# New layouts for the transfers, statistics loads four deep and begun in the output stage, and bf16 parts made per step, in a two-layer image kernel

**Profiler page.** The page is one execution under the profiler, slowest core; times in us unless marked ns, Lnnn a source line. Parts: engine busy times, 40 slices in busy tenths (PEclk is TensorE's granted clock), DMA queues, the critical chain, the costliest instruction groups (busy, mean ns, idle before and its releaser), DMA issues.

```text
span 4841.9 us, 39775 instructions
## 1 busy us (share of the span) xinstructions
PE 3802.2 (79%) x12644; PEld 1643.9 (34%) x12644; DVE 3324.7 (69%) x4760; ACT 1750.5 (36%) x2430; POOL 400.0 (8%) x428
## 2 busy tenths in 40 slices
PE   3346649987889749987889848988798949997887
PEld 2004413322444313332444413333344413432222
DVE  2344439987767638987767746989677726897665
ACT  1453227775111027776111025778011104571000
POOL 0000000001211000000212000000211100002221
PEclk9668879998999879998999978999899979998888
DMA  5883378887989868878888867878888853357888
GB/s 170 320 321 115 90 247 275 267 284 274 334 319 339 304 222 298 281 275 279 325 316 320 335 210 277 288 251 313 296 319 329 328 181 108 111 203 280 334 340 334
DMA packets 361453, 1308.72 MB, mean 270 GB/s; under 512 B 36646, under 2 KB 71462, under 8 KB 295710
## 3 DMA queue, kind: packets, MB, share of 16 engines
q1 hardware_dynamic: 226078, 869.92, 52.4%
q10 hardware_dynamic: 135168, 436.26, 23.9%
HBM read 840.47 MB, written 465.58 MB: 270 GB/s over the span
## 4 chain that ended last, share of the span: by engine, by line
PE 51%; DMA 14%; DVE 10%; issue 8%; ACT 5%; ACTq 1%; POOL 1%; SPq 0%; DVEq 0%; POOLq 0%
PE bank L692 11%; PE bank L660 9%; PE bank L623 7%; DMA Y<-proj_d 5%; DMA Z<-gate_d 5%; PE bank L695 4%; PE bank L641 4%; PE bank L644 3%; DVE ring L1266 3%; PE bank L547 3%; PE bank L579 2%; PE bank L587 2%; PE bank L569 2%; DMA Z<-pool_d 2%; PE bank L560 2%
## 5 line engine op out<-in xcount | busy, mean ns | idle before, releaser
L692 PE MATMUL bank<-Z,wup 128*128 128x512 f32 x2048 | 998.8, 630 | 153.1 <-DVE ring L1266 63.4
L1266 DVE TENSOR_TENSOR ring<-ring,bank 128x1024 f32<-128x1024 f32 x512 | 601.6, 1216 | 402.7 <-PE bank L695 391.2
L623 PE MATMUL bank<-Z,wpool 128*128 128x512 f32 x1024 | 506.5, 618 | 155.0 <-issue 104.3
L692 PEld LDWEIGHTS bank<-Z,wup 128*128 128x128 f32 x2048 | 399.6, 201 | 648.2 <-issue 500.4
L714 ACT ACTIVATE Z<-ring 128x2048 bf16<-128x2048 f32 x256 | 487.8, 1905 | 208.7 <-ACT Z L721 79.2
L547 PE MATMUL bank<-ring,wproj 128*32 128x512 f32 x2048 | 307.2, 727 | 222.1 <-DMA ring<-in_x 162.8
L996 DVE TENSOR_TENSOR Z<-ring 128x1024 f32<-128x1024 f32 x256 | 312.3, 1220 | 241.8 <-DMA ring<-in_x 239.6
L660 PE MATMUL bank<-Y,taps 128*128 128x512 f32 x1040 | 473.4, 597 | 4.3 <-ACT Y L837 4.3
L918 POOL TENSOR_TENSOR Y<-Y,Z 128x512 f32<-128x512 f32 x128 | 162.1, 1266 | 3132.2 <-DMA Z<-gate_d 3132.2
L623 PEld LDWEIGHTS bank<-Z,wpool 128*128 128x128 f32 x1024 | 196.1, 196 | 459.2 <-issue 378.8
L641 PE MATMUL bank<-Y,wscan 128*128 128x512 f32 x512 | 306.9, 681 | 19.4 <-ACT Y L834 19.4
(11 more groups left out here) (163 smaller groups left out, 4429.8 us busy)
## 6 DMA issues: line engine op xcount, KB each, us to landing
ring<-in_x SPq DMA_DIRECT2D x512, 1024.0 KB, 8.7
out<-ring ACTq DMA_DIRECT2D x256, 1024.0 KB, 10.8
Z<-pool_d SPq DMA_DIRECT2D x256, 512.0 KB, 5.1
pool_d<-Z SPq DMA_DIRECT2D x128, 512.0 KB, 4.4
proj_d<-Z ACTq DMA_DIRECT2D x128, 256.0 KB
sum_d<-Z SPq DMA_DIRECT2D x128, 256.0 KB, 4.9
gate_d<-Z ACTq DMA_DIRECT2D x128, 256.0 KB, 4.7
Z<-sum_d ACTq DMA_DIRECT2D x128, 256.0 KB, 5.5
```

The source lines that it names most:

```text
L623: mm(dst, wpool[:, h, o * P:(o + 1) * P], pl[j % 2][:, h, :], start=h == 0, stop=False)
L692: mm(bank[:, 2 * pair[e] + m, :], wup[:, h * P:(h + 1) * P], up[p % 2][:, a:a + 512], start=True, stop=False)
L1266: tt(xv, xv, bank[:, 2 * pair:2 * pair + 2, :].rearrange("p k n -> p (k n)"), ALU.add).then_inc(s["added"], 1)
```

**Starting point.**

- time, median of 3 runs (lowest, highest): 4839.96 us (4839.52, 4848.91)
- time of the profiled execution: 4843.75 us
- its span: 4841.9 us
- TensorE, VectorE, ScalarE, GpSimd busy: 79%, 69%, 36%, 8%
- DMA over the span: 1308.72 MB, 270 GB/s
- granted clock of TensorE, mean: 0.895

**Task.**

```python
# x: (4, 256, 256, 256) f32
# layer 0
xp = einsum('bchw,mc->bmhw', x, w_in)              # 16 channels
fs = fft2(xp)                                      # ortho, shifted
gain = where(r > 0.8 * 128, 1 + 0.5 * tanh(einsum('ahw,cahw->chw', aw, weights[:, :, ridx])), 1)
x_enh = ifft2((abs(fs) + 1e-8) * gain * exp(1j * angle(fs))).real
x = x + einsum('bmhw,cm->bchw', x_enh, w_out)
# layer 1
y = (x - mean(x, (1, 2, 3))) * rsqrt(var(x, (1, 2, 3)) + 1e-5) * gn_w + gn_b
y = mean of 2x2 pixels of y                        # 128 x 128
y, gate = split(einsum('oc,bchw->bohw', w_in, y))  # 128 channels each
y = silu(depthwise_conv3x3(y))
rows = bidirectional gated scan along the rows; cols = the same along the columns
y = 0.5 * (rows + cols) * sigmoid(gate)
out = x + resize_bilinear(einsum('oc,bchw->bohw', w_out, y), 256, 256)
```

**Change tried.** Layouts: `proj_d` is stored as (step, quarter, channel, 512 pixels), so that a store writes it in one piece; the image of the Fourier part has neighbouring lines on one partition (`fwd` is permuted alike, and the matmuls take every second column); the statistics tiles have channel-major partitions (the block mask and the repeated weights follow); the load of the enhanced image has the channels outermost. The statistics loads go into four buffers and the first four are issued in stage E before; for that the Fourier pieces go into the first 58 of 64 units. The bf16 parts are made per step of 256 columns and stored in two halves. The setup (gain table in 17 chunks, mixing of weights) is done between the steps of the first stage A. The diff, cut; `finish_setup`, `mix_weights`, `gain_chunk`, `tanh_chunk` and `move_rowb` hold the lines that stood at the start of their engines' programs.

```diff
+GCHUNKS = NSLOT // 16
...
+FOURIER_UNITS = 58
+
+
 def pieces_of(i):
 
-    return range(PIECES * i // 64, PIECES * (i + 1) // 64)
+    return range(PIECES * i // FOURIER_UNITS, PIECES * (i + 1) // FOURIER_UNITS) if i < FOURIER_UNITS else ()
...
-        proj_d = scratch("proj_d", [B, 2 * CM, PIX])
+        proj_d = scratch("proj_d", [B, 32, 4, 2 * CM, 512])
...
-        xe_t = [yv(q * 1024, 1024) for q in range(2)]
-        xq_t = [yv(2048 + q * 1024, 1024) for q in range(2)]
-        vsum = [yv(4096 + q * 512, 512) for q in range(2)]
-        pe_t, res = yv(5120, 2048), yv(7168, 2048)
-        part = [yv(9216 + j * 1024, 1024).bitcast(BF16) for j in range(3)]
+        xe_t = [yv(q * 1024, 1024) for q in range(4)]
+        xq_t = [yv(4096 + q * 1024, 1024) for q in range(4)]
+        vsum = [yv(8192 + q * 512, 512) for q in range(2)]
+        pe_t = yv(9216, 2048)
+        res = [yv(11264 + q * 256, 256) for q in range(2)]
+        part = [yv(11776 + j * 1024, 1024).bitcast(BF16) for j in range(3)]
...
+            def load_basis(n):
                 if n >= 2:
                     sp.wait_ge(s["gain_ps"], n - 1)
                 sp.dma_start(basis[n % 2], t["basis"][:, 16 * n:16 * n + 16, :]).then_inc(s[f"basis_in{n % 2}"], 16)
+            load_basis(0)
+            load_basis(1)
...
-                sp.dma_start(img[c % 4], proj_d[b, c, :].rearrange("(t p n) -> p t n", t=2, p=P)).then_inc(s[f"img_in{c % 4}"], 16)
+                sp.dma_start(img[c % 4], proj_d[b, :, :, c, :].rearrange("p k (t n) -> (p k) t n", t=2)).then_inc(s[f"img_in{c % 4}"], 16)
...
+            def load_stats(b, it):
+                if it >= 4:
+                    sp.wait_ge(s["st_done"], 8 * b + it - 3)
+                sp.dma_start(xe_t[it % 4], xe_d[b].rearrange("m (g n) -> (m g) n", g=8)[:, it * 1024:(it + 1) * 1024])\
+                  .then_inc(s[f"st_in{it % 4}"], 16)
+                second = proj_d[b, :, :, CM:2 * CM, :].rearrange("(g q) k m n -> q k m g n", q=4)[it // 2]
+                for j in range(2):
+                    sp.dma_start(xq_t[it % 4][:, j * 512:(j + 1) * 512], second[2 * (it % 2) + j]).then_inc(s[f"st_in{it % 4}"], 16)
+
+            def start_stats(b):
+
+                if b:
+                    sp.wait_ge(s["up_rows"], 32 * (b - 1) + 24)
+                for q in range(2):
+                    sp.wait_ge(s[f"xe_out{q}"], 128 * (b + 1))
+                for it in range(4):
+                    load_stats(b, it)
...
+                        if a % 2 and 2 <= a // 2 + 2 < GCHUNKS:
+                            load_basis(a // 2 + 2)
+                        if a == 2 * GCHUNKS + 5:
+                            move_rowb()
...
-                    def load_stats(it):
-                        if it >= 2:
-                            sp.wait_ge(s["st_done"], 8 * b + it - 1)
-                        for dst, src in ((xe_t[it % 2], xe_d[b]), (xq_t[it % 2], proj_d[b, CM:2 * CM])):
-                            sp.dma_start(dst, src.rearrange("m (g n) -> g m n", g=8)[:, :, it * 1024:(it + 1) * 1024])\
-                              .then_inc(s[f"st_in{it % 2}"], 16)
-                    load_stats(0)
-                    load_stats(1)
+                    def store_parts(half):
+                        sp.wait_ge(s["part_c"], 8 * b + 4 * half + 4)
+                        px = slice(half * 1024, half * 1024 + 1024)
+                        for i, src in enumerate((0, 1, 2, 0, 1, 0)):
+                            sp.dma_start(ps_d[b, i].rearrange("m (g n) -> (m g) n", g=8)[:, px], part[src][:, px]).then_inc(s["ps_out"], 16)
+                    if b == 0:
+                        start_stats(b)
                     for it in range(8):
+                        if it + 4 < 8:
+                            load_stats(b, it + 4)
                         if other is not None:
                             for a in halves_in_stats(it):
                                 half_step(other, a)
-                        if it + 2 < 8:
-                            load_stats(it + 2)
+                        if it == 6:
+                            store_parts(0)
...
-                    for n, (sem, src) in enumerate((("part_a", 0), ("part_a", 0), ("part_a", 0), ("part_b", 1), ("part_b", 1), ("part_c", 2))):
-                        i = (0, 3, 5, 1, 4, 2)[n]
-                        sp.wait_ge(s[sem], b + 1)
-                        sp.dma_start(ps_d[b, i].rearrange("m (g n) -> g m n", g=8), part[src]).then_inc(s["ps_out"], 16)
-                    sp.wait_ge(s["ps_out"], 96 * (b + 1))
+                    store_parts(1)
+                    sp.wait_ge(s["ps_out"], 192 * (b + 1))
...
+                        if other is not None and i == FOURIER_UNITS + 2:
+                            start_stats(other)
...
+                        if p < GCHUNKS:
+                            gain_chunk(p)
+                        if p == GCHUNKS:
+                            mix_weights()
                         project(b, p)
...
-                act.dma_start(proj_d[b, :, p * 2048:(p + 1) * 2048].rearrange("m (k n) -> k m n", k=4), pstage[q]).then_inc(s[f"proj_out{q}"], 16)
+                act.dma_start(proj_d[b, p].rearrange("k m n -> (k m) n"), pstage[q]).then_inc(s[f"proj_out{q}"], 16)
...
-                    act.dma_start(xe_d[b, c, :].rearrange("(t p n) -> p t n", t=2, p=P),
+                    act.dma_start(xe_d[b, c, :].rearrange("(p t n) -> p t n", t=2, p=P),
...
+                        if a % 2 == 0 and a // 2 < GCHUNKS:
+                            tanh_chunk(a // 2)
                         half_step(b, a)
...
+                    def split_a(it):
+                        px = slice(it * 256, it * 256 + 256)
+                        act.wait_ge(s["ve_stat"], 16 * b + 2 * it + 2)
+                        A(part[0][:, px], pe_t[:, px], ACT.Copy).then_inc(s["part_a"], 1)
+
+                    def split_b(it):
+                        px = slice(it * 256, it * 256 + 256)
+                        act.wait_ge(s["res_a"], 8 * b + it + 1)
+                        A(part[1][:, px], res[it % 2], ACT.Copy).then_inc(s["part_b"], 1)
                     for it in range(8):
+                        split_a(it)
+                        if it:
+                            split_b(it - 1)
...
-                    A(part[0], pe_t, ACT.Copy).then_inc(s["part_a"], 1)
+                    split_b(7)
...
-                        px = xe_d[b, :, g * 4096:(g + 1) * 4096].rearrange("m (j k n) -> k j m n", j=2, k=4)
+                        px = xe_d[b, :, g * 4096:(g + 1) * 4096].rearrange("m (j k n) -> k m j n", j=2, k=4)
...
+                        if a == 2 * GCHUNKS + 8:
+                            finish_setup()
...
+                    def rest_of(it):
+                        px = slice(it * 256, it * 256 + 256)
+                        dve.wait_ge(s["part_a"], 8 * b + it + 1)
+                        if it >= 2:
+                            dve.wait_ge(s["part_c"], 8 * b + it - 1)
+                        tt(res[it % 2], pe_t[:, px], part[0][:, px], ALU.subtract).then_inc(s["res_a"], 1)
+
+                    def last_of(it):
+                        px = slice(it * 256, it * 256 + 256)
+                        dve.wait_ge(s["part_b"], 8 * b + it + 1)
+                        tt(part[2][:, px], res[it % 2], part[1][:, px], ALU.subtract).then_inc(s["part_c"], 1)
...
+                        if it:
+                            rest_of(it - 1)
+                        if it >= 2:
+                            last_of(it - 2)
+                    last_of(6)
+                    rest_of(7)
...
-    block = (_np.arange(P)[:, None] // CM == _np.arange(P)[None, :] // CM).astype(_np.float32)
+    block = (_np.arange(P)[:, None] % 8 == _np.arange(P)[None, :] % 8).astype(_np.float32)
```

More of the change, by code:

```diff
@@ L117, in columns @@
     for j in range(2):
-        c[:, 16 + j] = part % 2 == j
+        c[:, 16 + j] = np.arange(P) % 2 == j
     c[:, 18] = 0.5
@@ L242, in build @@
         extra = yv(7200, 256).rearrange("p (m k) -> p m k", m=CM)
+        wt6 = yv(7456, 192).rearrange("p (t n) -> p t n", t=2)
         rawpool = yv(3328, 512).rearrange("p (t n) -> p t n", t=2)
[L246 to L250 removed]
+        xe_t = [yv(q * 1024, 1024) for q in range(4)]
[4 more added lines that the diff above has]
+        part = [yv(11776 + j * 1024, 1024).bitcast(BF16) for j in range(3)]
         def zv(a, n):
@@ L294, in of_lines @@
             return a.rearrange("p (r w) -> p w r", w=4) if col else rows4(a)
-        names = """consts_in basis_in0 basis_in1 gain_ps gain_t rowb_out rowb_in ve_setup te_setup mv_setup phase
+        names = """consts_in basis_in0 basis_in1 gain_ps gain_t rowb_out rowb_in ve_setup te_setup phase
         x_in0 x_in1 x_in2 x_in3 x_in4 x_in5 x_out0 x_out1 x_out2 x_out3 x_out4 x_out5
@@ L300, in build @@
         uv_ready sq_ready m_ready root_ready ew_done ve_ew
-        st_in0 st_in1 gram_ps ve_stat st_done part_a res_a part_b part_c tot_in tot_ps var_set var_root stat_done ps_out
```

(114 more changed lines are left out.)

15 lines of the change are left out of this document (removed).

**Estimate beforehand.** Transfers were taken to set much of the output stages' pace, TensorE to hold the layer, nothing busy to bind the statistics, whose chain is loads. Gains 80 + 190 - 40 + 95 = 325 us from 4840 give 4515 us, range 4400 to 4620.

**After the run.** Change in run time: -6.9%.

The changed kernel takes 4506.18 us, median of 4 runs (4500.16 to 4509.23), against 4839.74 us (4836.40 to 4848.91) before: ratio 0.9306, 95% interval 0.929 to 0.9323. That is 333.6 us less, and inside the range. The span of the profiled execution goes from 4841.9 to 4498.4 us.

A forecast was written before the change was run, and what follows sets the result against it.

The forecast's parts named there:

- the Fourier and layer stages, put at nothing: Layer stage, held by TensorE, claimed to hardly change; the sum has no term for it or for the Fourier stage.
- Setup, forecast 80 us gained: Kernel start: setup run beside the first stage instead of ahead of it, net gain about 80 us.
- the wait of 42.6 us: First stage: claimed to wait for the setup until 70 + 42.6 = 112.6 us.
- the 26 us put down for the loads: First stage: cost of the setup's 8 MB of basis loads, some 26 us at 322 GB/s.
- Statistics, forecast 190 us gained: Statistics stages: 97 us for 147 three times and 72 for 112 at the last, 190 us gained.
- bound by nothing that is busy: Statistics stage: TensorE busy 57 and VectorE 53 of 147 us, DMA at 215 GB/s; the chain is loads.
- about 300 GB/s: Statistics stage: rate assumed for the 27.5 MB remaining after 4 MB move out, needing 92 us.
- The hole of 28 us before the layer: End of statistics stage: bf16 parts stored whole and read back; claimed to shrink with parts made in each step.
- Output stages, forecast 55 us gained (95 less 40): Four output stages: 95 us gained from the enhanced image's loads, 40 us lost to loads taken over.
- The gain from the load of the enhanced image: Output stages: outermost size 16 instead of two spreads better over DMA engines; 20 us in each of three, 35 in the last.
- The 40 us put down for early loads: Three output stages: each takes over 4 MB of statistics loads, 13 us three times, 40 us lost.
- its way to a slower kernel: Packing and early loads stretch three output stages 150 us, 2 KB pieces slow statistics loads: about 4960 us; slower at 0.03.

**Why the prediction was right, and where it missed.**

The forecast was 4515 us, from 4400 to 4620; 4506.2 was measured, 333.6 us less than before. The main cause is the order of dimensions in the statistics transfers (the loads of the enhanced image and of `proj_d`, and the stores of the bf16 parts): with that alone, on the kernel before, the time was 4656.5 us, 180 us less, and the four statistics stages fell from 506 to 329 us. The same kind of change in the load of the enhanced image in the output stage is the second: alone it gave 4745.3 us, 91 us less. The setup beside the first stage is the third with 76 us in the trace, and packing the Fourier pieces into 58 of 64 units took 76 us back.

That the sum came so near is in part luck. In the traces, which are 343.5 us apart where 325 were forecast, the statistics gave 34 us more than put down, the output stages 25 less, the setup 4 less, and the Fourier and layer stages, put at nothing, gave 13.

- **Setup, forecast 80 us gained.** The first stage ends at 318.6 instead of 394.6 us: 76. The reasoning held: the setup is taken off the front and its basis loads are paid as bytes. That stretch then ran at 339 GB/s with the DMA engines 0.99 busy, for 316 and 0.86 in the first stage before. One reading was wrong: the prediction added the wait of 42.6 us to the start of its view, 70 us, and had the setup end at 112.6 us. The wait had begun earlier, and the first stage went on at 102.1 us. Less the 26 us put down for the loads, that gives the 76 us measured; from 112.6 it gave 86, which was rounded down to 80.
- **Statistics, forecast 190 us gained; 224 measured.** The prediction read the stage as bound by nothing that is busy, which the trace bears out, and took its bytes at about 300 GB/s. They moved faster: the second statistics stage took 77 us at 370 GB/s, with a DMA share of 1.02. It also left open what would lift the rate. It is the layout: undone in the changed kernel, with four buffers and early loads kept, the stages grew from 282 to 378 us and the kernel to 4613.3 us. The hole of 28 us before the layer did shrink, to 13.5, and the stated reason is half of it: parts made per step, with the old layouts, gave 17.5, and the layouts, with whole parts, 17.8. In the time of the changed kernel it doesn't show: with the parts made whole at the end it took 4501.3 us, no worse.
- **Output stages, forecast 55 us gained (95 less 40); 30 measured, with errors that partly cancel.** The gain from the load of the enhanced image was called a guess, 20 us in each of three stages and 35 in the last. Alone it gave 22 us in the three together and 66 in the last: the sum, 88, is near, its parts are not. The 40 us put down for early loads were 16. The step that failed is the one that is missing: the packing of the Fourier pieces, which the prediction named only in its way to a slower kernel, at 150 us together with the early loads, and left out of the sum. It costs 76 us in the medians (4504.2 with 58 units, 4427.7 with 64, both without early loads), 55 of them in the output stages. The 14 us by which the three stages with 64 units (1478.9 us) lie below those with the load reordered alone (1492.6 us) belong to the other layouts or the rest of the change; no run takes them apart.
- **Early start.** Its bytes were counted rightly as moved and not removed. Without it the changed kernel took 4504.2 us, 2 us less than with it: it pays for nothing, and it is what the packing was for. With neither, the kernel took 4427.7 us, 78 us less than as it was changed.
- **Four buffers.** With the layouts right and the rest as before the statistics stages took 329 us, in the changed kernel without early loads and packing 289. That leaves 40 us for four buffers, the second layout of `proj_d` and the finer parts together; since the parts changed nothing, depth or that layout is the likely owner, but neither was run alone.

Why packing costs is read from the traces: in an output stage with 58 units TensorE waited 55 us before matmuls of Fourier pieces, with 64 units 36, and units with two pieces are 18 against 12. Meanwhile the middle of the stage had idle transfers (0.79 at 293 GB/s, for 0.91 at 331), and the units without pieces, at 391 GB/s, didn't make up for it. That two pieces in one unit wait for each other is the likely reading; the number of such units was not varied otherwise.

**What to carry to other kernels.**

Where a stage has no busy engine and slow loads, look first at the order of dimensions in its transfers. Here an outermost size of 8 in the statistics transfers cost more than four buffers, early starts and finer parts together gave back (378 us with the old order and all of these, 329 with the new order and none), and the untouched loads beside them landed in 12.0 us for 7.8. Before loads are drawn ahead into a stage, ask whether that stage is full: here they only moved, and the room made for them by squeezing other work into fewer units cost 76 us. Work that is mixed into a stage was cheapest here when it was spread evenly to the last unit.

**What the runs showed of the hardware that was not expected.**

- Small transfers with a small outermost size weigh far beyond their bytes: 4 MB of 150 MB in the last output stage, in loads of 64 KB with an outermost size of 2 or of 16, decided between 329 and 385 GB/s.
- The full rate of the core's transfers was 370 GB/s over the second statistics stage and 385 over the last output stage, with the DMA share at 1.02 and 0.97; the 300 that the forecast went by was too low.
- TensorE's granted clock in the statistics stage was 0.70 with the long waits (1671 to 1806 us before) and 0.81 with the short ones (1545 to 1622 us after), and its busy time for the same 162 matmuls fell from 53.7 to 47.2 us. The two levels are 1.2 and 2.4 GHz, so it ran at the upper one for more of the stage.
